# One input tensor in DRAM, and a small early read of its first 2 MB

## The diff under test

All inputs are laid end to end, in the order of the loads, in one flat DRAM tensor per core, and every load reads its part of it. GpSimd's first instruction becomes a DMA that reads 16 elements (64 bytes) from the start of each of 128 stretches of 4096 elements (16 KB), that is of the first 2 MB, into a tile that nothing reads; GpSimd waits for it much later, ahead of its DMA of the output bias. The shapes of the loads and everything else stay.

```diff
+        ahead = sb("ahead", [P, ahead_rows.shape[1]])
...
+        ahead_in = sem("ahead_in")
...
+            pool.dma_start(ahead[:], ahead_rows).then_inc(ahead_in, 16)
             lows = iter(POOL_LOW)
             for _ in range(len(POOL_LOW) - NC):
                 weight_low(next(lows))
...
                 if (h, c) == (0, NC - 1):
+                    pool.wait_ge(ahead_in, 16)
                     add_bias()
...
+    order = [("wk", 0), ("xT", 0, 0), ("wq", 0), ("xT", 0, 1), ("wk", 1), ("biases",), ("wq", 1)]
+    for c in range(2, NC):
+        order += [("wk", c), ("wq", c)]
+        if c == 3:
+            order.append(("tables",))
+        if c == NC - 2:
+            order.append(("cond",))
+    order += [("xT", 1, 0), ("xT", 1, 1)] + [(w, c) for w in ("wv", "wo") for c in range(NC)]
+    order += [("x", t) for t in range(TILES)] + [("bo",)]
...
-        in_maps.append({"in_" + k: np.ascontiguousarray(v) for k, v in {**common, **own}.items()})
+        parts = {**common, **own}
+        in_maps.append({"in_all": np.concatenate([piece(parts, name).ravel() for name in order])})
...
+    whole = nc.dram_tensor("in_all", in_maps[0]["in_all"].shape, mb.dt.float32, kind="ExternalInput").ap()
+    at, start = {}, 0
+    for name in order:
+        shape = piece(parts, name).shape
+        size = math.prod(shape)
+        flat = whole[start:start + size]
+        at[name] = flat.rearrange("(p a b) -> p a b", p=P, a=shape[1]) if len(shape) == 3 else flat.rearrange("(p n) -> p n", p=P)
+        start += size
...
+    ahead_rows = whole[0:P * 4096].rearrange("(p n) -> p n", p=P)[:, 0:16]
```

More of the change, by code:

```diff
@@ L106, with build @@
 COPIES = FIRST_COPIES + LATER_COPIES
-def build(nc, xT, wts, cond_rows, bo_rows, biases_in, tables_in, out):
+def build(nc, xT, wts, cond_rows, bo_rows, biases_in, tables_in, ahead_rows, out):
     with ExitStack() as ctx:
@@ L866, in _ @@
                 if (h, c) == (0, NC - 1):
+                    pool.wait_ge(ahead_in, 16)
                     add_bias()
 def kernel(**inputs):
+    import math
     import numpy as np
@@ L903, with piece @@
     }
+    order = [("wk", 0), ("xT", 0, 0), ("wq", 0), ("xT", 0, 1), ("wk", 1), ("biases",), ("wq", 1)]
[7 more added lines that the diff above has]
+    order += [("x", t) for t in range(TILES)] + [("bo",)]
+    def piece(parts, name):
+        return parts[name[0]][name[1:]]
     in_maps = []
@@ L915 @@
         }
-        in_maps.append({"in_" + k: np.ascontiguousarray(v) for k, v in {**common, **own}.items()})
+        parts = {**common, **own}
+        in_maps.append({"in_all": np.concatenate([piece(parts, name).ravel() for name in order])})
     nc = bacc.Bacc("TRN2", target_bir_lowering=False, num_devices=1)
-    ap = {k[3:]: nc.dram_tensor(k, v.shape, mb.dt.from_np(v.dtype), kind="ExternalInput").ap()
-          for k, v in in_maps[0].items()}
-    out = nc.dram_tensor("out", (TILES, P, C), mb.dt.float32, kind="ExternalOutput").ap()
-    wide = {"k": ap["wk"], "q": ap["wq"], "o": ap["wo"], "v": ap["wv"], "x": ap["x"]}
-    build(nc, ap["xT"], wide, ap["cond"], ap["bo"], ap["biases"], ap["tables"], out)
+    whole = nc.dram_tensor("in_all", in_maps[0]["in_all"].shape, mb.dt.float32, kind="ExternalInput").ap()
[6 more added lines that the diff above has]
+        start += size
+    out = nc.dram_tensor("out", (TILES, P, C), mb.dt.float32, kind="ExternalOutput").ap()
+    ahead_rows = whole[0:P * 4096].rearrange("(p n) -> p n", p=P)[:, 0:16]
+    wide = {w: [at["w" + w, c] for c in range(NC)] for w in "kqvo"}
+    wide["x"] = [at["x", t] for t in range(TILES)]
+    x_parts = {(h, n): at["xT", h, n] for h in range(2) for n in range(2)}
+    build(nc, x_parts, wide, at["cond",], at["bo",], at["biases",], at["tables",], ahead_rows, out)
     got = run(nc, in_maps, core_ids=list(range(CORES)))
```

## What the kernel has to compute

```python
q = (x @ WQ_w + WQ_b).reshape(Bx, Lx, nh, d)          # nh = 16 heads, d = 64
k = (x @ WK_w + WK_b).reshape(Bx, Lx, nh, d)
ak = (ax @ WK_w + WK_b).reshape(Bx, 1, nh, d)         # ax: the condition
av = (ax @ WV_w + WV_b).reshape(Bx, 1, nh, d)
pad_k = jnp.pad(k, ((0, 0), (1, 1), (0, 0), (0, 0)))
k_shift = jnp.stack([pad_k[:, t:Lx + t] for t in range(3)], axis=3)
K = jnp.concatenate([akb, k_shift], axis=3)           # akb, avb: ak, av broadcast
V = jnp.concatenate([avb, k_shift], axis=3)
scores = jnp.einsum('blhd,blhjd->blhj', q, K) / jnp.sqrt(jnp.float32(d))
alphas = jax.nn.softmax(scores, axis=-1)
att = jnp.einsum('blhj,blhjd->blhd', alphas, V).reshape(Bx, Lx, nh * d)
x = x + att @ WO_w + WO_b
```

## Baseline

| what | value |
|---|---|
| median of 3 runs (lowest to highest) | 86.58 us (86.52 to 87.15) |
| the profiled execution's own time | 86.52 us |
| its span on the slowest core (core 4) | 84.7 us |
| spans of the 8 cores | 83.8 us (core 1) to 84.7 us (core 4) |
| granted TensorE clock of the 8 cores | 0.998 to 1.000 |
| PE, DVE, POOL, ACT busy | 79.7, 62.6, 57.8, 43.2 us |
| DMA | 13.07 MB, mean 154 GB/s |
| chain that ended last | PE 85%, DMA 8% (the load of x_raw) |

### One profiled run, no edit

How to read it: one execution, slowest core, us unless ns; L and a number is a source line. 1 busy time by engine, 2 the same in 40 slices (tenths; PEclk the granted TensorE clock), 3 DMA queues, 4 the chain that set the end, 5 groups by cost and what they waited for, 6 DMA issues and landing times.

```text
span 84.7 us, 1588 instructions; the slowest of 8 cores (83.8 to 84.7 us)
## 1 busy us (share of the span) xinstructions
PE 79.7 (94%) x578; PEld 71.9 (85%) x578; DVE 62.6 (74%) x97; ACT 43.2 (51%) x106; POOL 57.8 (68%) x64
## 2 busy tenths in 40 slices
PE   4995999999999999999999999999999999999960
PEld 4783799999999997999999997996779888888850
DVE  2061625695578886995999899498997999987780
ACT  6332489645869180599236775443420074657000
POOL 0000199999999989909989999998870489981000
PEclk9999999999999999999999999999999999999999
DMA  2979999999989996489977600000004991000094
GB/s 29 289 85 269 341 293 285 314 163 264 213 244 305 310 321 181 136 162 190 218 209 188 147 13 0 0 0 8 4 0 65 194 205 31 0 0 0 0 342 153
DMA packets 7447, 13.07 MB, mean 154 GB/s; under 512 B 912, under 2 KB 1296, under 8 KB 7440
## 3 DMA queue, kind: packets, MB, share of 16 engines
q1 hardware_dynamic: 6912, 11.93, 53.2%
q0 software_dynamic: 528, 1.05, 7.2%
HBM read 11.93 MB, written 1.05 MB: 153 GB/s over the span
## 4 chain that ended last, share of the span: by engine, by line
PE 85%; DMA 8%; SPq 1%; DVE 1%; issue 1%; ACT 1%
PE ps_q L349 27%; PE ps_k L349 27%; DMA x_raw<-in_xT 8%; PE ps_o L410 4%; PE ps_k L448 4%; PE ps_k L451 4%; PE ps_k L447 4%; PE ps_o L447 3%; PE ps_o L451 2%; PE ps_q L448 2%; PE ps_q L447 2%; PE ps_o L448 2%; PE ps_q L451 2%; PE ps_s L423 1%; SPq L306 1%; PE ps_s L421 1%
## 5 line engine op out<-in xcount | busy, mean ns | idle before, releaser
L800 POOL TENSOR_TENSOR wk_lo<-raw,wk_hi 128x512 fp32r<-128x512 f32 x7 | 9.2, 1313 | 10.0 <-ACT wk_hi L516 10.0
L670 DVE SCALAR_TENSOR_TENSOR value_terms_apart<-keys,key_to_value,ps_s 128x768 f32<-128x768 f32 x12 | 12.0, 1005 | 0.5 <-PE ps_s L423 0.5
L349 PE MATMUL ps_q<-x_hi,wq_hi 128*128 128x256 f32 x64 | 10.8, 287 | 0.9 <-ACT wq_hi L516 0.9
L540 ACT ACTIVATE keys<-ps_k,neg_cond_key 128x257 f32<-128x257 f32 (+1 forms) x16 | 7.6, 476 | 7.6 <-PE ps_k L349 7.6
L651 DVE SCALAR_TENSOR_TENSOR score_terms_apart<-ps_q,biases,keys 128x768 f32<-128x768 f32 x8 | 8.1, 1015 | 4.0 <-PE ps_q L349 2.8
L349 PE MATMUL ps_k<-x_hi,wk_hi 128*128 128x258 f32 (+1 forms) x64 | 10.9, 290 | 0.2 <-ACT x_hi L523 0.2
L832 POOL TENSOR_TENSOR pair_value<-value_terms_apart 128x256 f32<-128x256 f32 x11 | 8.2, 742 | 3.8 <-DVE value_terms_apart L670 3.6
L349 PE MATMUL ps_k<-x_lo,wk_hi 128*128 128x258 f32 (+1 forms) x64 | 10.6, 286 | 0.0
L349 PE MATMUL ps_q<-x_hi,wq_lo 128*128 128x256 f32 x64 | 10.5, 284 | 0.0
L349 PEld LDWEIGHTS ps_q<-x_hi,wq_hi 128*128 128x128 f32 x64 | 8.7, 189 | 2.0 <-ACT wq_hi L516 1.4
L349 PE MATMUL ps_q<-x_lo,wq_hi 128*128 128x256 f32 x64 | 10.4, 281 | 0.0
(11 more groups left out here) (108 smaller groups left out, 170.4 us busy)
## 6 DMA issues: line engine op xcount, KB each, us to landing
raw<-in_wk SPq DMA_DIRECT2D x8, 256.0 KB, 5.5
raw<-in_wq SPq DMA_DIRECT2D x8, 256.0 KB, 6.1
raw<-in_wv SPq DMA_DIRECT2D x8, 256.0 KB, 6.4
raw<-in_wo SPq DMA_DIRECT2D x8, 256.0 KB, 4.5
x_raw<-in_xT SPq DMA_DIRECT2D x4, 264.0 KB, 5.7
raw<-in_x SPq DMA_DIRECT2D x4, 256.0 KB, 5.6
raw<-in_bo POOLq DMA_DIRECT2D x1, 1024.0 KB, 9.0
out<-raw SPq DMA_DIRECT2D x3, 256.0 KB, 2.2
```

The costliest lines, as they stand in the source:

```text
L349: mm = pe.matmul(dst, stat[a](k), mov[b](k), start=(a, b, k) == (0, 0, 0), stop=(a, b, k) == last)
L540: act.activation(dst, src, ACT.Identity, bias=neg_cond_key[:, c:c + 1]).then_inc(k_ready, 1)
L670: dve.scalar_tensor_tensor(value_term[n % V_SLOTS], window(c, h), key_to_value[:, c:c + 1], alpha, ALU.add, ALU.mult).then_inc(value_term_ ...
L800: pool.tensor_tensor(w_lo[w][:, c, :], raw_slot(item), w_hi[w][:, c, :].bitcast(F32), ALU.subtract).then_inc(w_low_pool, 1)
```

## Timing with the edit

Change in run time: +1.6%.

The change made the kernel slower: 88.16 us (median of 4 runs, 88.14 to 88.41) against 86.87 us before (median of 4 runs beside it, 86.52 to 87.70), a ratio of 1.016 with a 95% interval of 1.0123 to 1.0198 (ratios are formed over the compared executions and need not be the quotient of the medians). Medians, ratios and core counts leave out executions with one die over 1% longer than the other at a lower clock, or over 1.5% above the kernel's fastest: 5 of 10 of the layout alone and 4 of 10 of the small read alone, against 3 of 71 of the kernel before; in eight of these nine a core's clock had fallen as in all four executions of the change, so the price of each part alone is understated beside that of the change.

The account below looks back on a forecast made before the run. The prediction took the early part to be bound by when the first four loads land; without the hole, 86.58 - 1.13 (0.94 + 0.19) = 85.45 us. It predicted 85.5 us, range 85.0 to 86.9 us.

Parts of the forecast that it names:

- What bounds the start: Early kernel: TensorE idles 0.94 us for the first query weight and 0.19 us for the second half of the tokens.
- a hole between 4 and 6 us: Early loads: the core moves 316 GB/s between 3 and 4 us but 29 GB/s between 5 and 6 us, transfers queued.
- The failed step: Early loads: if the hole is the price of first reading fresh memory, a small early read takes it off them.
- a vanished hole: Early loads: both TensorE idle times go, giving 85.45 us; a part of the hole left over gives about 86 us.
- 128 packets: Small early read: the change adds 128 packets of 64 bytes and one issue on GpSimd, idle before about 10 us.
- The layout, taken as neutral: Kernel inputs: laid end to end in load order, with no time counted for it.
- The cap of 1.13 us: TensorE's early waits: at most 0.94 + 0.19 = 1.13 us goes, as the keys' first matmuls wait for the warm-up.
- The way to the other side: Early loads: small reads meet the slow access and delay them another microsecond, about 87.4 us; slower by over 1% given 0.12.

## Afterwards

### Why the prediction was wrong

The forecast was 85.5 us, faster; the kernel takes 88.16 us, slower by 1.6% (1.0123 to 1.0198 in the ratio).

**The main cause.** On some of the eight cores the first query weight lands later than before (at ScalarE at 7.44 us on the mean and 8.20 us at the latest, against 6.79 and 7.46 us), TensorE stands idle for it, and on a few of these cores its clock then falls to half for over 3 us. The time is that of the slowest core, so one such core per execution is enough. In the four executions of the change 7 of 32 core spans show the fallen clock and take 85.7 to 86.6 us; the others end by 85.4 us. With four more warm-up matmuls in the gap, so that TensorE has work there, the change took 87.32 us and a core's clock fell to about 0.98 on the mean in 1 of 10 executions instead of 4 of 4, while the same matmuls did nothing that shows to the kernel before (ratio 0.9995). The late loads without the fall thus cost about 87.32 - 86.46 = 0.86 us against the kernel before beside that run. The fall costs between 0.4 and 0.8 us more: 88.16 - 87.32 = 0.84 us between the medians, but 0.43 us when each is set against its own kernel before (86.87 and 86.46 us), and the intervals of the two ratios, 1.0123 to 1.0198 and 1.0058 to 1.0147, overlap.

**What bounds the start: right in the wait, not shown in its reason.** The prediction said that TensorE waits for the first query weight and for the second half of the tokens because the transfers have a hole between 4 and 6 us. The wait for the query weight is what grew, from 0.94 us on the slowest core before to 1.50 us on the slowest core after; the last token piece came no later (8.50 us at ScalarE on the mean, 8.62 us before). But between 2 and 7 us a core moved 1.02 MB on the mean in both kernels, so the weight came later without the loads as a whole being slower: the depth of the hole alone does not set when this load lands.

**The failed step: that a small early read could take the slowness off the loads.** The forecast, 85.5 us, was that of a vanished hole. The hole stayed: 73 GB/s between 4 and 5 us on the slowest core, after 362 GB/s in the microsecond before; over the eight cores 134 GB/s between 4 and 6 us, against 114 GB/s before. The read did not go ahead. Issued at 1.27 us, it landed at about 7.0 us on that core, while the third load, the query weight, had been issued at 1.66 us: the read was itself under way through the slow stretch. It was not 128 packets either, as the prediction counted; the profile has 32 packets more than before (7479 against 7447). Alone, with the tensors apart, it made the kernel slower, by a ratio of 1.0054 (1.0004 to 1.0104). Whether first access is what makes the stretch slow was never shown, neither by the rows nor by these runs.

**The layout, taken as neutral, was not.** The prediction gave the layout no price. One tensor laid out input by input indeed took 86.31 us (ratio 0.9992), but in load order, without the small read, the median was 87.10 us, and 6 of 40 core spans were over 85.0 us against 5 of 232 before; the ratio, 1.0037 (0.9983 to 1.0090), leaves its size open. In one execution of it, of 88.21 us, the first query weight was at ScalarE at 7.92 us on one core, whose TensorE waited 1.56 us and lost its clock (span 85.9 us); another core waited 2.08 us for its second query weight, kept its clock and took 86.4 us. So the layout alone can make the weight late, and a late load can set the time with the clock intact. Over all executions a core's mean clock fell to about 0.98 in 4 of 10 with the layout alone, in 4 of 10 with the small read alone, in 2 of 31 of the kernel before beside them, and in 4 of 4 of the change: the fall was more frequent with either part. Why the layout delays the weight is open. With each piece padded to start at a multiple of 256 KB the load order took 86.49 us, which may point at where the pieces start, but these runs were made on different occasions and their intervals overlap.

**The cap of 1.13 us: not tried.** The two waits of TensorE, 0.94 and 0.19 us, were to be the gain from a hole that vanishes, and the change did not make it vanish.

**The way to the other side: named, too small.** The prediction put small reads that hold up the loads by another microsecond at 87.4 us, though 86.58 + 1 is 87.6 us, and its range, up to 86.9 us, left this case out. The direction came true: the query weight came later. That the reads were what held it up is not shown, as the layout alone can do it too. What this way lacked was the clock: it counted a longer wait as the wait alone, whereas on some cores the work after the wait ran at half speed as well. Two cores of one execution show the size: one waited 1.62 us, kept its clock and ended at 85.0 us; the other waited 1.50 us, lost its clock and ended at 86.4 us. Between the query rows that followed the wait and the next key chunk, the second fell 1.34 - 0.15 = 1.2 us further behind the first.

The Trainium skill, in TensorE: Matmul & The Clock Gate, section "HAM oscillation — how this bites in real kernels", tells of such a case: a wait for a DMA lets TensorE's clock fall, and the next work starts cold. The trace agrees on the fall, with a granted clock of 0.50 between 10 and 13 us on the core that fell, and only in part on the cold start: this core went back to work at 8.89 us at a clock of 1.00 and fell about a microsecond later (0.86 on the mean from 9.5 to 10 us), while a core in the run of the layout alone went back to work at 8.60 us and was at 0.50 from 9.0 us on. The wait's length alone does not tell which core falls: the cores that waited 1.62 us here and 2.08 us there kept their clock.

### What to carry to other kernels

Where eight cores run the same program and the slowest sets the time, look at how a change spreads the landing of the first loads over the cores, and not at one core's profile: the layout in load order left the middle core where it was (84.1 us against 84.2 us) and sent more cores past 85.0 us. A gap in TensorE's work near the start can cost more than its length, since the clock may fall behind it; matmuls on zeros in the gap kept the clock up here, took back 0.4 to 0.8 us of the change's price, and cost nothing that shows in the kernel before. A transfer meant to run ahead of others has to be seen landing ahead of them before anything is expected of it.

### What the runs showed of the hardware

- A granted clock of 0.50, the lower of TensorE's two levels (1.2 against 2.4 GHz), came about 1 us after work had begun again: on the slowest core TensorE was idle from 7.4 to 8.9 us, the clock fell shortly before 10 us and was back after 13 us. With the layout alone another core, idle for 1.56 us, was at 0.50 within half a microsecond of going back to work.
- An 8 KB read issued by GpSimd at 1.27 us took 4.2 to 6.0 us to land on the eight cores, near the 6.2 us of the 264 KB token pieces (median).
- With loads of the same shapes and sizes from one DRAM tensor, 1 of 96 core spans were over 85.0 us where it was laid out input by input, and 6 of 40 in load order. The two were measured on different occasions, so that the order or the places of the inputs make the difference is likely, not shown; why they would is open.
- Between 2 and 7 us a core moved as much before as in the change (1.02 MB on the mean), yet the first query weight was at ScalarE 0.65 us later on the mean (7.44 against 6.79 us).
